# Turning half of the attention probabilities of two tiles by VectorE blocks and transfers inside SBUF

## The diff under test

In tiles 1 and 2 the first half (units 0 to 3) is no longer transposed by TensorE. VectorE transposes each normalised unit in place in blocks of 32x32 (tp), and the sync engine then moves the 16 blocks of 32 partitions of the whole half to their places with 16 transfers of 64 KB from SBUF to SBUF (move, 32 rows of 2 KB each). The exponentials of the next tile's first half and the context product wait for all 16. The other halves keep transposes and copies. The layout of the probabilities and of their transposes has blocks of 32 now, so exponentials, normalisations, copies and context products read or write runs of 32 elements. All engine orders and the order of the loads are dealt anew; of them the parts around the change are shown. Some steps change engine: GpSimd gets `lo.ctx.0`, `lo.w2.0`, `lo.wq.2`, `lo.wv.3` and five more, and gives up `lo.wk.3`, `lo.wo.3`, `xnorm.3.0`, `ynorm.0.1`, `ynorm.1.0` and five more.

```diff
+BLOCK = 32
+BLOCKS = P // BLOCK
...
     "tensor": """
...
-        Q.2.3 X.0.0 X.0.1 S.1.1 T.1.0 T.1.1 O.0.0 O.0.1 T.1.2 T.1.3 T.1.4 Z.0.0 S.2.0 XT.3.0 XT.3.1 F.0.0 T.1.5
-        T.1.6 T.1.7 Q.3.0 Q.3.1 Q.3.2 X.1.0 X.1.1 S.2.1 T.2.0 T.2.1 O.1.0 O.1.1 T.2.2 Z.0.1 S.3.0 Z.1.0 T.2.3 Q.3.3
-        T.2.4 F.0.1 F.1.0 T.2.5 T.2.6 T.2.7 T.3.0 T.3.1 X.2.0 X.2.1 S.3.1 Z.1.1 O.2.0 O.2.1 T.3.2 F.1.1 T.3.3 T.3.4
...
+        Q.1.3 XT.2.0 XT.2.1 S.0.1 V.0.0 T.0.0 T.0.1 Q.2.0 Q.2.1 T.0.2 S.1.0 T.0.3 T.0.4 T.0.5 T.0.6 Q.2.2 Q.2.3
+        T.0.7 X.0.0 S.1.1 X.0.1 XT.3.0 O.0.0 O.0.1 XT.3.1 S.2.0 Z.0.0 T.1.4 T.1.5 F.0.0 T.1.6 T.1.7 Q.3.0 Q.3.1
+        Q.3.2 X.1.0 X.1.1 S.2.1 Q.3.3 O.1.0 O.1.1 T.2.4 Z.0.1 S.3.0 Z.1.0 F.0.1 F.1.0 T.2.5 T.2.6 T.2.7 T.3.0 X.2.0
+        X.2.1 S.3.1 T.3.1 O.2.0 Z.1.1 O.2.1 F.1.1 T.3.2 T.3.3 T.3.4 T.3.5 T.3.6 T.3.7 X.3.0 X.3.1 Z.2.0 O.3.0 O.3.1
...
     "scalar": """
...
-        exp.1.5 exp.1.6 exp.1.7 copy.1.2 zhi.0.0 copy.1.3 xhi.3.0 xhi.3.1 exp.2.0 exp.2.1 copy.1.5 copy.1.6 copy.1.7
-        tanh.0.0 qhi.3.0 exp.2.2 exp.2.3 qhi.3.1 qhi.3.2 chi.1.0 chi.1.1 exp.2.4 exp.2.5 exp.2.6 exp.2.7 copy.2.2
-        zhi.0.1 zhi.1.0 exp.3.0 qhi.3.3 exp.3.1 exp.3.2 exp.3.3 tanh.0.1 copy.2.6 tanh.1.0 chi.2.0 chi.2.1 copy.3.0
...
+        exp.1.1 exp.1.2 exp.1.3 copy.0.7 qhi.2.2 qhi.2.3 chi.0.0 chi.0.1 exp.1.4 exp.1.5 exp.1.6 exp.1.7 xhi.3.0
+        xhi.3.1 zhi.0.0 copy.1.5 exp.2.0 exp.2.1 exp.2.2 exp.2.3 qhi.3.0 qhi.3.1 qhi.3.2 tanh.0.0 chi.1.0 chi.1.1
+        exp.2.4 exp.2.5 qhi.3.3 exp.2.6 exp.2.7 zhi.0.1 zhi.1.0 copy.2.4 exp.3.0 exp.3.1 exp.3.2 copy.2.5 tanh.0.1
+        exp.3.3 chi.2.0 chi.2.1 copy.3.0 tanh.1.0 exp.3.4 exp.3.5 zhi.1.1 exp.3.6 exp.3.7 copy.3.2 tanh.1.1 copy.3.4
...
     "vector": """
...
-        max.1.3 copy.0.6 copy.0.7 rec.1.1 rec.1.2 rec.1.3 qlo.2.2 qlo.2.3 clo.0.0 clo.0.1 copy.1.0 max.1.4 max.1.5
-        max.1.6 max.1.7 rec.1.4 res.0.0 ystat.0.0 copy.1.1 ynorm.0.0 res.0.1 ystat.0.1 copy.1.4 zlo.0.0 rec.1.5
-        rec.1.6 rec.1.7 max.2.0 max.2.1 xlo.3.0 rec.2.0 xlo.3.1 arg.0.0 max.2.2 max.2.3 rec.2.1 qlo.3.0 qlo.3.1
-        rec.2.2 rec.2.3 clo.1.0 clo.1.1 qlo.3.2 max.2.4 copy.2.0 max.2.5 max.2.6 max.2.7 rec.2.4 rec.2.5 res.1.0
-        ystat.1.0 copy.2.1 res.1.1 ystat.1.1 rec.2.6 rec.2.7 max.3.0 max.3.1 zlo.0.1 zlo.1.0 rec.3.0 copy.2.3
...
+        vals.0.0 copy.0.0 xnorm.3.0 rec.0.6 rec.0.7 qlo.2.0 qlo.2.1 max.1.0 max.1.1 copy.0.3 copy.0.4 rec.1.0
+        max.1.2 max.1.3 rec.1.1 copy.0.5 copy.0.6 rec.1.2 tp.1.0 tp.1.1 rec.1.3 tp.1.2 qlo.2.2 qlo.2.3 tp.1.3
+        max.1.4 max.1.5 clo.0.0 clo.0.1 max.1.6 max.1.7 xnorm.3.1 res.0.0 ystat.0.0 ynorm.0.0 rec.1.4 rec.1.5
+        rec.1.6 rec.1.7 xlo.3.0 xlo.3.1 res.0.1 zlo.0.0 copy.1.4 max.2.0 max.2.1 max.2.2 max.2.3 arg.0.0 rec.2.0
+        rec.2.1 ystat.0.1 copy.1.6 copy.1.7 rec.2.2 tp.2.0 rec.2.3 qlo.3.0 qlo.3.1 qlo.3.2 res2.0.0 tp.2.1 tp.2.2
+        tp.2.3 clo.1.0 max.2.4 max.2.5 clo.1.1 rec.2.4 max.2.6 max.2.7 res.1.0 ystat.1.0 ynorm.0.1 qlo.3.3 ynorm.1.0
...
+    "sync": """
+        move.1.0 store.0.0 move.2.0 store.0.1 store.1.0 store.1.1 store.2.0 store.2.1 store.3.0 store.3.1 store.3.2
 """,
...
+def halves_moved_by_dma():
+    return [(t, half) for name, t, half in steps_of("sync") if name == "move"]
...
+    by_dma = halves_moved_by_dma()
+    def count_moved(t, half):
+        return sum(h == half and u <= t for u, h in by_dma)
+    def count_transposed(t, n):
+        return sum((u, m // HG) not in by_dma and (u, m) <= (t, n) for u in range(TILES) for m in range(UNITS))
+    def count_copied(t, n):
+        return sum((u, n // HG) not in by_dma for u in range(t + 1))
...
-                probs_t = [sb("probs_t0", [P, CH, HG, TOK])]
+                probs_t = [sb("probs_t0", [P, BLOCKS, HG, SLOTS, BLOCK])]
...
-        probs = sb("probs", [P, UNITS, SLOTS, KEYS])
+        probs = sb("probs", [P, HALVES, HG * SLOTS * KEYS])
...
+        turned = [sem(f"turned{half}") for half in range(HALVES)]
+        copied = [sem(f"copied{n}") for n in range(UNITS)]
+        moved = [sem(f"moved{half}") for half in range(HALVES)]
...
+        def by_block(half):
+            return probs[:, half].rearrange("p (b h f) -> p b h f", b=BLOCKS, h=HG)
+        def unit(t, n):
+            half, h = divmod(n, HG)
+            if (t, half) in by_dma:
+                return by_block(half)[:, :, h].rearrange("p b (i k) -> p b i k", i=SLOTS)
+            return probs[:, half].rearrange("p (h i b k) -> p h b i k", h=HG, i=SLOTS, b=BLOCKS)[:, h]
+        def wait_moved(eng, half, t):
+            eng.wait_ge(moved[half], 16 * BLOCKS * BLOCKS * count_moved(t, half))
+        def wait_probs_read(eng, t, n):
+            half = n // HG
+            if (t, half) in by_dma:
+                wait_moved(eng, half, t)
+            elif t >= 0:
+                last = n if (t + 1, half) not in by_dma else half * HG + HG - 1
+                eng.wait_ge(ready["T"], count_transposed(t, last))
         def copy_probs_t(eng, copy, t, n):
             half, h = divmod(n, HG)
-            wait(eng, ready["T"], UNITS, t, n)
+            eng.wait_ge(ready["T"], count_transposed(t, n))
             wait(eng, ready["X"], HALVES, t - 1, half)
-            copy(probs_t[half][:, :, h], bank("T", t, n).rearrange("p (c t) -> p c t", c=CH)).then_inc(copied[n], 1)
+            dst = probs_t[half][:, :, h].rearrange("p b i k -> p i b k")
+            copy(dst, bank("T", t, n).rearrange("p (i b k) -> p i b k", i=SLOTS, b=BLOCKS)).then_inc(copied[n], 1)
...
+            def move(t, half):
+                wait(sp, ready["X"], HALVES, t - 1, half)
+                sp.wait_ge(turned[half], count_moved(t, half))
+                for to in range(BLOCKS):
+                    for at in range(BLOCKS):
+                        sp.dma_start(probs_t[half][BLOCK * to:BLOCK * (to + 1), at],
+                                     by_block(half)[BLOCK * at:BLOCK * (at + 1), to].rearrange(
+                                         "p h (i k) -> p h i k", i=SLOTS)).then_inc(moved[half], 16)
+            run = {"store": store, "move": move}
+            for name, t, n in steps_of("sync"):
+                run[name](t, n)
...
-                nc.gpsimd.tensor_tensor(probs[:, n], probs[:, n],
-                                        rden[:, n].unsqueeze(2).to_broadcast([P, SLOTS, KEYS]), ALU.mult).then_inc(norm_done, 1)
+                by_row = rden[:, n].unsqueeze(1).unsqueeze(3).to_broadcast([P, BLOCKS, SLOTS, BLOCK])
+                nc.gpsimd.tensor_tensor(unit(t, n), unit(t, n), by_row, ALU.mult).then_inc(norm_done, 1)
...
-                wait(act, ready["T"], UNITS, t - 1, n)
+                wait_probs_read(act, t - 1, n)
                 for i in range(SLOTS):
-                    last = nc.scalar.activation(probs[:, n, i], by_slot(ps[:, SCORE_BANKS[n % HG]])[:, i], ACT.Exp,
+                    scores = by_slot(ps[:, SCORE_BANKS[n % HG]])[:, i].rearrange("p (b k) -> p b k", b=BLOCKS)
+                    last = nc.scalar.activation(unit(t, n)[:, :, i], scores, ACT.Exp,
...
+            def turn(t, n):
+                wait(dve, norm_done, UNITS, t, n)
+                half, h = divmod(n, HG)
+                last = nc.vector.transpose(by_block(half)[:, :, h], by_block(half)[:, :, h])
+                if n % HG == HG - 1:
+                    last.then_inc(turned[n // HG], 1)
...
-                    last = nc.tensor.transpose(by_slot(dst)[:, i], probs[:, n, i], ident[:])
+                    src = probs[:, n // HG, (n % HG * SLOTS + i) * KEYS:(n % HG * SLOTS + i + 1) * KEYS]
+                    last = nc.tensor.transpose(by_slot(dst)[:, i], src, ident[:])
                 return last
+            def by_token(ap, c):
+                return ap[:, :, SUB * c:SUB * (c + 1)].rearrange("p b s k -> p s b k")
             def context(t, half):
                 dst = dense_bank("X", t, half)
                 pe.wait_ge(vals_done, 1)
-                for n in range(half * HG, (half + 1) * HG):
-                    wait(pe, copied[n], 1, t, 0)
+                if (t, half) in by_dma:
+                    wait_moved(pe, half, t)
+                else:
+                    for n in range(half * HG, (half + 1) * HG):
+                        pe.wait_ge(copied[n], count_copied(t, n))
                 for c in range(CH):
                     for h in range(HG):
                         f = ((CH * half + c) * HG + h) * HD
                         last = nc.tensor.matmul(dst[HD * h:HD * (h + 1), c * TOK:(c + 1) * TOK], vals[:, f:f + HD],
-                                                probs_t[half][:, c, h], start=True, stop=True,
+                                                by_token(probs_t[half][:, :, h], c), start=True, stop=True,
                                                 tile_position=(0, HD * h))
                 return last
```

(81 more changed lines are left out.)

## The program it belongs to

```python
def layernorm(x):
    m, v = mean(x, -1), var(x, -1)
    return (x - m) / sqrt(v + 1e-5)

def attention(q, k, v):                 # q: layernorm(x); k, v: the context
    qh, kh, vh = heads(q @ w_q.T + b_q), heads(k @ w_k.T + b_k), heads(v @ w_v.T + b_v)
    attn = softmax(einsum('bhtd,bhsd->bhts', qh, kh) * 32 ** -0.5, -1)
    return merge(einsum('bhts,bhsd->bhtd', attn, vh)) @ out_w.T + out_b

x = x + attention(layernorm(x), ctx, ctx)
x = x + tanh(layernorm(x) @ weight @ aux_weight1 @ aux_weight2 + bias)
```

## Baseline

| what | value |
|---|---|
| time, median of 3 (lowest to highest) | 154.48 us (154.34 to 154.66) |
| the profiled execution: its own time, its span | 155.16 us, 153.4 us (slowest core) |
| TensorE busy | 144.4 us, 94% of the span |
| VectorE, ScalarE, GpSimd busy | 112.5, 93.5, 79.7 us |
| granted TensorE clock, mean of each core | 0.997 to 1.000 |
| copies of probabilities from PSUM: 18 on VectorE, 14 on ScalarE | 0.680, 0.617 us each |
| normalisations of a unit on GpSimd: 32 | 1.040 us each (median) |

### One profiled run, no edit

The page is one execution under the profiler, slowest core; times in us unless marked ns, Lnnn a source line. Parts: engine busy times, 40 slices in busy tenths (PEclk is TensorE's granted clock), DMA queues, the critical chain, the costliest instruction groups (busy, mean ns, idle before and its releaser), DMA issues.

```text
span 153.4 us, 3516 instructions; the slowest of 8 cores (150.6 to 153.4 us)
## 1 busy us (share of the span) xinstructions
PE 144.4 (94%) x1254; PEld 123.3 (80%) x1254; DVE 112.5 (73%) x239; ACT 93.5 (61%) x349; POOL 79.7 (52%) x78
## 2 busy tenths in 40 slices
PE   7979969999999899999999999999999999999980
PEld 7858846889999789978888979898878885888870
DVE  0299869699889896869987629889449977575641
ACT  4025375174569979994987995959647927105130
POOL 1462002020530599999939929199870557934130
PEclk9999999999999999999999999999999999999999
DMA  5999999999000000000000000100010010100113
GB/s 140 214 303 289 308 334 308 350 265 279 19 6 0 4 0 0 4 0 4 2 0 0 4 0 6 71 0 6 0 68 4 0 67 2 73 0 0 68 68 137
DMA packets 6784, 13.06 MB, mean 85 GB/s; under 512 B 880, under 2 KB 1136, under 8 KB 6768
## 3 DMA queue, kind: packets, MB, share of 16 engines
q1 hardware_dynamic: 6768, 12.85, 27.4%
HBM read 10.75 MB, written 2.10 MB: 84 GB/s over the span
## 4 chain that ended last, share of the span: by engine, by line
PE 57%; POOL 15%; DMA 9%; SPq 5%; ACT 5%; DVE 4%; issue 3%; DVEq 0%; POOLq 0%
PE ps L584 38%; DMA w_raw<-in_w 7%; POOL probs L395 6%; PE ps L692 6%; PE ps L682 5%; SPq L363 4%; PE ps L606 4%; PE ps L703 4%; POOL wo_lo L275 3%; ACT probs L421 3%; POOL x_sb L318 2%; DMA out_y<-work 2%; POOL xn L282 1%; POOL wk_lo L275 1%; DVE st L534 1%
## 5 line engine op out<-in xcount | busy, mean ns | idle before, releaser
L421 ACT ACTIVATE probs<-ps,neg_max 128x128 f32<-128x128 f32 x128 | 45.0, 404 | 6.1 <-DVE neg_max L491 6.1
L395 POOL TENSOR_TENSOR probs<-probs,rden 128x512 f32<-128x512 f32 x32 | 33.2, 1060 | 18.6 <-DVE rden L496 18.6
L421 ACT ACTIVATION_READ_ACCUMULATOR probs<-ps,neg_max 128x1 f32 x128 | 31.3, 245 | 0.0
L491 DVE TENSOR_REDUCE neg_max<-ps 128x4 f32<-128x512 f32 x32 | 20.3, 678 | 0.9 <-PE ps L682 0.9
L584 PE MATMUL ps<-xn_t,wq_hi 128*128 128x256 f32 x128 | 19.0, 282 | 0.0
L584 PE MATMUL ps<-wo_hi,ctx_o 128*128 128x512 f32 x64 | 16.9, 396 | 0.2 <-ACT ctx_o L429 0.2
L584 PEld LDWEIGHTS ps<-xn_t,wq_hi 128*128 128x128 f32 x128 | 16.7, 188 | 0.2
L692 PE MATMUL ps<-ident,probs 128*128 128x128 f32 x128 | 16.3, 274 | 0.1
L692 PEld LDWEIGHTS ps<-ident,probs 128*128 128x128 f32 x128 | 14.3, 141 | 1.2 <-DVE q L511 0.2
L584 PEld LDWEIGHTS ps<-wo_hi,ctx_o 128*128 128x128 f32 x64 | 11.7, 188 | 2.7 <-issue 0.4
L682 PEld LDWEIGHTS ps<-keys,q 32*128 32x128 f32 x384 | 11.4, 186 | 2.4 <-issue 2.4
(11 more groups left out here) (107 smaller groups left out, 306.5 us busy)
## 6 DMA issues: line engine op xcount, KB each, us to landing
w_raw<-in_w SPq DMA_DIRECT2D x8, 256.0 KB, 7.9
x_sb<-in_x SPq DMA_DIRECT2D x4, 512.0 KB, 13.0
out_y<-work SPq DMA_DIRECT2D x7, 256.0 KB, 2.5
w_raw<-in_w_t SPq DMA_DIRECT2D x4, 256.0 KB, 6.3
wk_raw<-in_wk_t SPq DMA_DIRECT2D x4, 256.0 KB, 11.0
wo_raw<-in_wo_t SPq DMA_DIRECT2D x4, 256.0 KB, 11.8
wq_raw<-in_wq_t SPq DMA_DIRECT2D x4, 256.0 KB, 12.2
wv_raw<-in_wv_t SPq DMA_DIRECT2D x4, 256.0 KB, 12.9
```

The costliest lines, as they stand in the source:

```text
L395: nc.gpsimd.tensor_tensor(probs[:, n], probs[:, n], rden[:, n].unsqueeze(2).to_broadcast([P, SLOTS, KEYS]), ALU.mult).then_inc(norm_done, 1)
L421: last = nc.scalar.activation(probs[:, n, i], by_slot(ps[:, SCORE_BANKS[n % HG]])[:, i], ACT.Exp, bias=neg_max[:, n, i:i + 1], accum_out=d ...
L491: nc.vector.tensor_reduce(neg_max[:, n], by_slot(ps[:, SCORE_BANKS[n % HG]]), AX.X, ALU.max, negate=True).then_inc(max_done, 1)
```

## Measured

New time over old: 0.989, so faster.

The kernel took 152.80 us (median of 7, 152.39 to 153.72) against 154.68 us before (7 runs): ratio 0.989, 95% interval 0.986 to 0.993. Timed again in a later session it took 152.79 us against 154.04 us: ratio 0.992, interval 0.988 to 0.995. So it is faster, by 1.3 to 1.9 us, about 1%. The profiled execution took 152.71 us, with a span of 150.9 us on its slowest core.

What follows compares the result with a forecast made beforehand. The prediction took TensorE to bound the kernel from 60 us to the end, nine tenths or more busy in nearly every slice. 154.5 - 3.5 + 0.5 = 151.5 us, between 149.5 and 154.2 us.

Steps and rivals of the forecast that it cites:

- Eight units are worth 3.5 us: On TensorE, removing eight of 32 units of probability transposes, 0.44 us each, was to save about 3.5 us.
- Turns cost what copies cost, and runs of 32 cost nothing: On VectorE, a block transpose was taken as a 0.68 us copy, some 2 us more work; 32-element runs changed nothing.
- 16 transfers take 9.8 us: Placing each half from one queue: 16 issues of 0.45 us plus 2.6 us landing, about 9.8 us.
- ScalarE waits 1 to 3 us in each of two tiles, and only 0.5 us of it comes back: Exponentials waiting for the moved half, mostly hidden behind TensorE's other steps, were to give back about 0.5 us.
- New orders and loads count as zero, plus or minus one: Dealing the engine orders and loads anew was counted as zero, plus or minus one us.
- The side that would have made it slower, 4 us of waits: Longer transfers, steps behind them standing 4 us in all, new start order losing 0.5 us: 155.5 us; slower 0.14.

## Afterwards

### Why the prediction was nearly right, and which term was too small

The main cause of the measured gain is that eight of 32 transpose units left TensorE in a stretch in which it had next to no idle time (0.1 of 60.4 us). Given back in place, each remaining unit of the two tiles done twice, they cost 2.55 us (152.79 to 155.34 us), more than the whole gain of 1.3 to 1.9 us. The forecast gain was 3.0 us: the direction and the source were right, the size was not.

- **Eight units are worth 3.5 us: right.** By the timelines, each step counted to the start of the next, the probability transposes between the first and the last context product took 10.5 us of TensorE before and 7.1 us where nothing waited for the transfers; eight units done double added 3.5 us again.
- **Turns cost what copies cost, and runs of 32 cost nothing: right.** A turn took 0.68 us; a normalisation 1.046 us (1.060 before), a context matmul 0.383 us (0.382 before). The Trainium skill, page "VectorE: DVE Perf Modes", section "The three transpose paths", says that VectorE turns blocks of 32x32 only, each by itself; this kernel agrees, since each half took 16 further transfers to set the blocks in their places.
- **16 transfers take 9.8 us: too small.** The 0.45 us for an issue was read from one load at the start; others of the same chain took up to 0.74 us. Here the median issue took 0.58 us and the longest 2.6, so a half took 9.9 to 11.8 us to issue and 11.3 to 13.2 us from its first issue to its last landing. The halves lay in place at 81.7 to 83.6 us and 104.0 to 105.4 us all the same, close to the forecast 82 and 104 us, because the transfers began some 2 us earlier than was reckoned, at about 70 and 92 us. That these two misses cancelled was luck. The Trainium skill, page "DMA: Bandwidth & Descriptors", section "Issuing engines are not separate DMA queues", says that the time to initiate a DMA "is usually small relative to the DMA itself"; here one issue of 0.58 us stands against 2.0 us from issue to landing, and with 16 in a row on one queue it is the issues that set the length of a move.
- **ScalarE waits 1 to 3 us in each of two tiles, and only 0.5 us of it comes back: this step failed, by its size.** The wait was the one foreseen, exponentials that may not overwrite the half before it is moved, and it was as long as foreseen: 1.0 to 2.5 us at tile 2, tile 3 or both, in 15 of the 16 cores of two profiles. But less of it is hidden than the prediction had. In the core with the longest wait the exponentials of tile 3 began 2.50 us late; through a reciprocal and two bank readings in VectorE's in-order queue this became 0.98 us of idle TensorE. With a second buffer, so that no exponential waits for the moves, the kernel took 151.38 instead of 152.79 us: the wait costs 1.4 us, not 0.5.
- **New orders and loads count as zero, plus or minus one: right within its margin.** In the mean of the cores the first scores came 0.3 us later (0.2 us earlier when timed again). The stretch after the last context product grew by 0.4 us, but with the second buffer it was 25.2 us against 25.1 before. What the new order does cost is 0.5 us between the context products of tiles 0 and 1, where it parts two steps of TensorE that stood in one piece. Still the orders are needed: with the moves put into the old ones cores 0 to 3 took 158.4 to 160.8 us against 152.1 us before, and with two buffers and the turns placed later the kernel took 160.1 us against 154.0, since TensorE then waited 4.4 us and, in seven of eight cores, its granted clock fell behind the waits, to 0.50 to 0.58 in the lowest 4 us.

With 1.4 us for the wait and 0.5 us for the new order, as measured, the prediction's sum comes to 152.9 us, where 152.8 us was measured. From the 154.04 us of before in the later session it comes to 152.4 us, where 152.79 us was measured, so there 0.35 us stay unexplained. The side that would have made it slower, 4 us of waits, didn't come in this form, but the old orders show that it was close: there the same moves ended 4% above before.

### What to carry to other kernels

Work taken from the engine that is never idle pays its full length only if what replaces it releases its buffers as early: ask what may not be overwritten until the new path has read it, and give that a second buffer, which here doubled the gain from 1.3 to 2.7 us. Cost a transfer cut into many pieces by the issues on one queue, not by the landing of one. A change that moves work between in-order queues can't be judged without dealing the orders anew: the same step in the old orders, in the two placings tried, was 4% slower than no change.

### What the runs showed of the hardware

At the start the clock of all four cores of a die fell together. In the profile after, core 5's windows (us; busy time and count of TensorE, weight loads, VectorE, ScalarE, GpSimd; granted clock; DMA share; GB/s) read 0.81 of full speed from 19 to 31 us, with TensorE busy in all of it:

```profile
16.00:19.00 3.00, 3.00 (x15) 2.48 (x14) 2.67 (x5) 1.62 (x3) 1.37 (x1) 0.97 1.03 330
19.00:22.00 3.00, 3.00 (x17) 2.63 (x16) 3.00 (x7) 2.61 (x7) 0.32 (x1) 0.81 1.02 343
...
25.00:28.00 3.00, 3.00 (x13) 2.48 (x12) 1.92 (x6) 1.19 (x3) 1.46 (x2) 0.81 1.07 346
```

That is neither the 2.4 nor the 1.2 GHz level. The Trainium skill, page "TensorE: Matmul & The Clock Gate", section "Seeing it yourself", tells of a peak-current limit that takes a whole die to 13/16 of the clock; 0.81 from 22 to 31 us on all four cores of this die agrees. The Trainium skill also says there that the limit holds while the load lasts, and in this the trace differs: from 80 to 120 us the same core was as busy at a granted clock of 1.00. The other die's four cores, as busy, read 0.81 to 0.82 from 19 to 22 us, 1.00 from 25 to 31 us and 0.81 to 0.84 from 34 to 37 us.
